# Convolution tables made in parts between the first token steps, and a projection put ahead of a transpose

## The diff under test

- The tables' chain on VectorE is cut into functions. They are called between the moments and the normalization of chunks 0 and 1, behind chunk 2 (`output_weights`) and in chunk 3 (`lag_column`).
- The chain's first part waits only for `lr_li` and `steps`, which are loaded first, and no longer for all small loads; the load of `mirror` is dropped.
- Tokens and pieces of chunks 0 to 4 are queued ahead of the store of the lag values; the 12 `hankel` loads come in fours behind chunks 5, 6 and 7 (before: four at once, then pairs behind chunks 2 to 5).
- TensorE does the projection of chunk n-1 between the first and the second transposes of chunk n (before: behind both), and the products of the tables in step 2.
- ScalarE does the decay and the sines in step 0, and keeps the turned tables in step 3.

```diff
@@ SyncE
-            load(lr_li[:, :], a["lr_li"])
-            load(steps[:, :], a["steps"])
...
-            load(m["mirror"][:, :], a["mirror"])
...
-            for n in range(2):
+            sp.dma_start(lr_li[:, :], a["lr_li"]).then_inc(steps_in, 16)
+            sp.dma_start(steps[:, :], a["steps"]).then_inc(steps_in, 16)
+            load_x(0)
...
+            load_piece(0)
+            for n in range(1, TABLE_CHUNKS + 3):
                 load_x(n)
                 load_piece(n)
             sp.wait_ge(table_ready, LAGS)
             sp.dma_start(m["lags"], gz[:, :]).then_inc(gz_stored, 16)
             sp.wait_ge(gz_stored, 16)
-            for g in range(LAG_SLOTS):
-                load_hankel(sp, m, g)
-            for n in range(2, CHUNKS):
+            for n in range(TABLE_CHUNKS + 3, CHUNKS):
                 load_x(n)
                 load_piece(n)
-                if n < 6:
-                    for g in range(2 * n, 2 * n + 2):
-                        load_hankel(sp, m, g)
+                for g in range(4 * (n - TABLE_CHUNKS - 3), 4 * (n - TABLE_CHUNKS - 3) + 4):
+                    load_hankel(sp, m, g)
+            for g in range(4 * (CHUNKS - TABLE_CHUNKS - 3), LAGS_AHEAD):
+                load_hankel(sp, m, g)
@@ ScalarE
+            nc.scalar.preload_act_table_set(EXP_AND_LN)
+            act.wait_ge(table_ready, EPS_MADE)
             for n in range(CHUNKS + 3):
                 if n < CHUNKS:
                     scale(n)
+                if n == 0:
+                    decay_and_waves()
+                    act.wait_ge(loaded, 16 * N_LOADS)
+                if n == TABLE_CHUNKS + 1:
+                    keep_turned()
                 if 1 <= n < CHUNKS + 1:
                     evict(n - 1)
...
@@ TensorE
             def turn_rows(n):
                 now(pe, x_normed, n)
...
                 last.then_inc(turned.sem, 1)
+
+            def turn_renormed(n):
                 now(pe, x_renormed, n)
...
                     turn_rows(n)
                 if n >= 1:
                     project(n - 1)
+                if n == TABLE_CHUNKS:
+                    table_products()
+                if n < CHUNKS:
+                    turn_renormed(n)
@@ VectorE
-            dve.wait_ge(loaded, 16 * N_LOADS)
-            link(v.memset(m["cols"][:, 11:12], EPS))
...
-            for n in range(CHUNKS + 2):
+            v.memset(m["cols"][:, 11:12], EPS).then_inc(table_ready, 1)
+            exponents()
+            turns_per_step()
+            moments_of_x(0)
+            phases()
+            norm_x(0)
+            begin_series()
+            terms(9, 6)
+            moments_of_x(1)
+            powers()
+            norm_x(1)
+            terms(5, 2)
+            gains()
+            for n in range(2, CHUNKS + 2):
                 if n < CHUNKS:
                     moments_of_x(n)
-                if n >= 2:
-                    moments_of_d(n - 2)
+                if n == TABLE_CHUNKS + 1:
+                    lag_column()
+                moments_of_d(n - 2)
                 if n < CHUNKS:
                     norm_x(n)
-                if n >= 2:
-                    offset_d(n - 2)
+                offset_d(n - 2)
+                if n == TABLE_CHUNKS:
+                    output_weights()
```

More of the change, by code:

```diff
@@ L123, in dss_and_windows_and_decay @@
             sb("ACC", [P, KT, TOKENS])
-            sb("mirror", [P, P])
             sb("U", [P, TILES, P])
@@ L184, in stage_tables_and_tokens @@
         S, E = m["S"], m["E"]
+        steps_in = sem("tb_steps_in")
         loaded = sem("tb_loaded")
@@ L188, in stage_tables_and_tokens @@
         table_ready = sem("tb_table_ready")
-        LAM, PHASES, WEIGHTS, LAGS = 1, 3, 4, 5
+        EPS_MADE, LAM, PHASES, WEIGHTS, LAGS = 1, 2, 4, 5, 6
         waves = sem("tb_waves")
@@ L193, in stage_tables_and_tokens @@
         gz_stored = sem("tb_gz_stored")
-        N_LOADS = 10
+        N_LOADS = 7
+        TABLE_CHUNKS = 2
         xin = sb("tk_x", [P, 2, SUB, DIM])
@@ L246, in _ @@
             col = m["cols"]
-            load(lr_li[:, :], a["lr_li"])
-            load(steps[:, :], a["steps"])
-            load(CRn[:, :], a["CR"])
-            load(CIn[:, :], a["CI"])
-            load(m["ident"][:, :], a["ident"])
-            load(m["mirror"][:, :], a["mirror"])
[L253 to L256, removed]
             def load_x(n):
@@ L264, in load_piece @@
                 sp.dma_start(whole[:, n % 2, :, :], gate_pieces[:, 2 * n:2 * n + 2, 0:GATE_PIECE]).then_inc(rows_in[n % 2].sem, 16)
-            for n in range(2):
+            sp.dma_start(lr_li[:, :], a["lr_li"]).then_inc(steps_in, 16)
+            sp.dma_start(steps[:, :], a["steps"]).then_inc(steps_in, 16)
+            load_x(0)
+            load(col[:, 0:7], a["cols"])
+            load(m["ident"][:, :], a["ident"])
+            load(m["Wdin"][:, :, :], a["Wdin"].rearrange("(k p) n -> p k n", p=P))
+            load(CRn[:, :], a["CR"])
+            load(CIn[:, :], a["CI"])
+            load(m["n2"][:, 0, :], a["n2_w"].rearrange("(o n) -> o n", o=1).to_broadcast([P, P]))
+            load(m["n2"][:, 1, :], a["n2_b"].rearrange("(o n) -> o n", o=1).to_broadcast([P, P]))
+            load_piece(0)
+            for n in range(1, TABLE_CHUNKS + 3):
                 load_x(n)
@@ L271, in _, with decay_and_waves, keep_turned @@
             sp.wait_ge(gz_stored, 16)
-            for g in range(LAG_SLOTS):
-                load_hankel(sp, m, g)
-            for n in range(2, CHUNKS):
+            for n in range(TABLE_CHUNKS + 3, CHUNKS):
                 load_x(n)
                 load_piece(n)
-                if n < 6:
-                    for g in range(2 * n, 2 * n + 2):
-                        load_hankel(sp, m, g)
+                for g in range(4 * (n - TABLE_CHUNKS - 3), 4 * (n - TABLE_CHUNKS - 3) + 4):
+                    load_hankel(sp, m, g)
+            for g in range(4 * (CHUNKS - TABLE_CHUNKS - 3), LAGS_AHEAD):
+                load_hankel(sp, m, g)
         @block.scalar
         def _(act):
[L283 to L288, removed]
-            f = nc.scalar.activation
-            f(E[:, :, :], ps[:, 7, 0:2 * P].rearrange("p (r n) -> p r n", r=2), ACT.Copy)
-            nc.scalar.preload_act_table_set(EXP_AND_LN)
+            f = nc.scalar.activation
+            def decay_and_waves():
+                act.wait_ge(steps_in, 2 * 16)
+                act.wait_ge(table_ready, LAM)
+                f(mag[:, :], steps[:, :], ACT.Exp, scale=lam[:, 0:1]).then_inc(waves, 1)
+                act.wait_ge(table_ready, PHASES)
+                f(trig[:, 0, :], ph[:, 0, :], ACT.Sin, scale=TURN).then_inc(waves, 1)
+                f(trig[:, 1, :], ph[:, 1, :], ACT.Sin, scale=TURN).then_inc(waves, 1)
+                nc.scalar.preload_act_table_set(EXP_AND_LN)
+            def keep_turned():
+                act.wait_ge(tables_turned, 4)
+                f(E[:, :, :], ps[:, 7, 0:2 * P].rearrange("p (r n) -> p r n", r=2), ACT.Copy)
             def part(n, at):
@@ L358, in _, with table_products @@
             pe.wait_ge(loaded, 16 * N_LOADS)
[L359 to L366, removed]
+            nc.tensor.transpose(ps[:, 6, P:2 * P], CRn[:, :], m["ident"][:, :]).then_inc(tables_turned, 1)
+            nc.tensor.transpose(ps[:, 6, 2 * P:3 * P], CIn[:, :], m["ident"][:, :]).then_inc(tables_turned, 1)
+            def table_products():
+                pe.wait_ge(table_ready, WEIGHTS)
+                nc.tensor.matmul(ps[:, 6, 0:P], m["Cr"][:, :], S[:, 0, P:2 * P], start=True, stop=False)
+                nc.tensor.matmul(ps[:, 6, 0:P], nCi[:, :], S[:, 1, P:2 * P], start=False, stop=True).then_inc(lag_values, 1)
+                nc.tensor.transpose(ps[:, 7, 0:P], S[:, 0, P:2 * P], m["ident"][:, :]).then_inc(tables_turned, 1)
+                nc.tensor.transpose(ps[:, 7, P:2 * P], S[:, 1, P:2 * P], m["ident"][:, :]).then_inc(tables_turned, 1)
             def turn_rows(n):
@@ L423, in _ @@
[L423 to L429, removed]
@@ L430, in _ @@
-            v.tensor_scalar(w[:, 39:40], lam[:, 0:1], 1.0, None, ALU.mult).then_inc(table_ready, 1)
-            li = lam[:, 1:2]
[L433 to L467, removed]
@@ L468, in _ @@
-            link(v.tensor_scalar(m["nPi"][:, :], S[:, 1, 0:P], -1.0, None, ALU.mult))
+            li = lam[:, 1:2]
             zr, zi = lam[:, 0:1], lam[:, 1:2]
             size, small, zc, sw, acc, t2 = w[:, 17:18], w[:, 18:19], w[:, 19:21], w[:, 21:23], w[:, 23:25], w[:, 25:27]
-            link(v.scalar_tensor_tensor(size, zr, -1.0, zi, ALU.mult, ALU.max))
-            link(v.tensor_scalar(small, size, 0.5, None, ALU.is_lt))
-            link(v.tensor_scalar(zc, lam, small, None, ALU.mult))
@@ L475, in _ @@
[L475 to L480, removed]
-                factorial //= kk
-                link(v.tensor_scalar(t2[:, 0:1], acc[:, 1:2], sw[:, 0:1], None, ALU.mult))
-                link(v.tensor_scalar(t2[:, 1:2], acc[:, 0:1], sw[:, 1:2], None, ALU.mult))
```

(117 more changed lines are left out.)

18 lines of the change are left out of this document (removed).

## What the kernel has to compute

```python
def _ln(x, w, b):
    m = x.mean(-1, keepdims=True)
    v = ((x - m) ** 2).mean(-1, keepdims=True)
    return (x - m) * jax.lax.rsqrt(v + 1e-05) * w + b

def _dss(x, n2_w, n2_b, LR, LI, CR, CI, D):       # L tokens x 128 channels
    xn = _ln(x, n2_w, n2_b)
    Lam = (-jnp.exp(LR) + 1j * jnp.exp(LI))
    S = jnp.exp(Lam[:, None] * t[None, :])
    Cc = (CR + 1j * CI) * ((jnp.exp(Lam) - 1.0) / Lam)
    K = jnp.einsum('hn,nl->lh', Cc, S).real
    y = <causal convolution of xn with K>          # by FFT in the reference
    return y + D * xn

xn0 = _layernorm(tokens)                           # 4096 x 256
x = _ln(xn0, n1_w, n1_b)
d = _dss(x @ Wdin, n2_w, n2_b, LR, LI, CR, CI, D)
out = ((d @ Wgate) * (x @ Wxg)) @ Wout + bout + xn0
```

## Where the time went without the edit

| what | value |
|---|---|
| median of 3 runs | 2115.6 us (2111.72 to 2119.14) |
| profiled execution, its own time | 2117.89 us |
| its span in the trace | 2116.1 us |
| TensorE (PE) busy | 1808.2 us (85%) |
| VectorE (DVE) busy | 1263.9 us (60%) |
| ScalarE (ACT) busy | 1122.7 us (53%) |
| GpSimd (POOL) busy | 564.1 us (27%) |
| busy tenths of PE in the first three of 40 slices | 1, 6, 5 |
| granted clock of TensorE, mean | 0.954 |

### Profiler output for the unedited kernel

The page is one execution under the profiler, slowest core; times in us unless marked ns, Lnnn a source line. Parts: engine busy times, 40 slices in busy tenths (PEclk is TensorE's granted clock), DMA queues, the critical chain, the costliest instruction groups (busy, mean ns, idle before and its releaser), DMA issues. The chain is left out here.

```text
span 2116.1 us, 33052 instructions
## 1 busy us (share of the span) xinstructions
PE 1808.2 (85%) x10178; PEld 941.6 (44%) x10296; DVE 1263.9 (60%) x2781; ACT 1122.7 (53%) x2440; POOL 564.1 (27%) x799
## 2 busy tenths in 40 slices
PE   1659999869999998999989989999899999857886
PEld 1544444325445444354453544535445354324555
DVE  5435354255765757557566576665765656337986
ACT  2723343346555565555655556556555565326674
POOL 0425665512413224132231321412313123200000
PEclk9779999979999999999999999999999999968998
DMA  3631212141120210202212221020110200030110
GB/s 90 173 111 51 77 59 86 61 87 30 32 53 6 59 40 20 59 0 59 52 39 50 73 50 40 20 59 16 43 40 20 59 20 20 1 103 25 64 41 30
DMA packets 74765, 106.82 MB, mean 50 GB/s; under 512 B 8528, under 2 KB 50384, under 8 KB 74448
## 3 DMA queue, kind: packets, MB, share of 16 engines
q1 hardware_dynamic: 74704, 106.08, 19.5%
HBM read 57.59 MB, written 14.90 MB: 34 GB/s over the span
## 5 line engine op out<-in xcount | busy, mean ns | idle before, releaser
L1866 POOL TENSOR_SCALAR norm_work<-norm_work,inv_sums 128x256 f32<-128x256 f32 x512 | 239.9, 482 | 329.1 <-DVE inv_sums L1594 329.1
L1875 POOL TENSOR_TENSOR wide<-hidden,wide 128x512 bf16<-128x512 f32 x96 | 113.9, 1193 | 643.4 <-ACT wide L1804 643.4
L1766 ACT ACTIVATE norm_work<-masked_ahead,neg_top 128x256 f32<-128x256 f32 x352 | 174.8, 498 | 113.8 <-DVE neg_top L1586 112.5
L94 PE MATMUL banks<-oT,layer_parts 128*128 128x512 bf16 (+1 forms) x495 | 189.7, 383 | 35.7 <-DVE hidden L1656 30.1
L1327 PE MATMUL banks<-ident,norm_work 128*128 128x128 f32 x1024 | 168.9, 288 | 48.1 <-POOL norm_work L1866 28.1
L95 PE MATMUL banks<-oT,layer_parts 128*128 128x512 bf16 (+1 forms) x497 | 189.4, 381 | 13.6 <-DVE hidden L1656 11.9
L96 PE MATMUL banks<-oT,layer_parts 128*128 128x512 bf16 (+1 forms) x497 | 189.4, 381 | 0.8
L1586 DVE CUSTOM_DVE_ANT_0 masked_ahead<-banks,mask 128x256 f32<-128x256 f32 x340 | 128.2, 418 | 67.0 <-PE banks L1310 58.6
L1343 PE MATMUL banks<-wide,V 128*64 128x128 f32 x2048 | 166.6, 287 | 0.0
L1310 PE MATMUL banks<-kT,q_hat 64*128 64x256 f32 x1024 | 156.1, 415 | 6.2 <-DVE kT L1538 6.2
L1327 PEld LDWEIGHTS banks<-ident,norm_work 128*128 128x128 f32 x1024 | 110.4, 142 | 113.3 <-POOL norm_work L1866 75.9
(11 more groups left out here) (325 smaller groups left out, 3829.7 us busy)
## 6 DMA issues: line engine op xcount, KB each, us to landing
halves_swapped<-raw SPq DMA_DIRECT2D x256, 128.0 KB, 2.3
rope<-in_rope SPq DMA_DIRECT2D x64, 256.0 KB, 5.0
whole_layer<-in_weights SPq DMA_DIRECT2D x16, 523.0 KB, 5.7
next_layer<-apart SPq DMA_DIRECT2D x16, 261.5 KB, 4.4
tk_x<-in_x SPq DMA_DIRECT2D x8, 512.0 KB, 5.0
hankel<-lags SPq DMA_DIRECT2D x8, 512.0 KB, 6.2
layer_parts<-lags SPq DMA_DIRECT2D x8, 512.0 KB, 7.0
gate_branch<-ACC SPq DMA_DIRECT2D x8, 512.0 KB, 3.2
```

What stands on the lines that cost most here:

```text
L94: nc.tensor.matmul(out, w(HI), x(HI), start=start, stop=False)
L1766: f(probs[:, u % (DEEP + 1), e, :], masked(u, e), ACT.Exp, scale=-1.0, bias=neg_top[:, u % DEEP, e:e + 1], accum_out=sums[:, w, h:h + 1]). ...
L1866: g.tensor_scalar(probs[:, u % (DEEP + 1), e, :], probs[:, u % (DEEP + 1), e, :], inv_sums[:, w, 2 * p + e:2 * p + e + 1], 1.0, ALU.mult, ...
L1875: g.tensor_tensor(hh[0:rows, LO, j, :], hidden[0:rows, j % 2, :], hh[0:rows, HI, j, :], ALU.subtract)\
```

## Expected

No engine was taken as full: VectorE's table chain, then a serial loop of 8.7 us steps, bound the stage. Gains of 22 + 4.5 - 3, about 24 us, gave 2092 us, with 2084 to 2101 in 8 cases of 10.

## On the chip

Faster: a run takes 1.1% less time than it did.

The changed kernel takes 2091.62 us (median of 4 runs, 2090.81 to 2093.79), beside 2116.52 us for the kernel before in the same comparison: ratio 0.9887, 95% interval 0.9867 to 0.9906. That is 24.9 us between the two medians and about 24 by the ratio. The profiled execution has a span of 2092.0 us, against 2116.1 before. Busy times hardly move (the work is the same); what moves is when it is done.

What follows compares the result with a forecast made beforehand.

Steps and rivals of the forecast that it cites:

- Tables and first chunks in one row on VectorE: On VectorE up to chunk 3: chain starts near 3.5 us, its waits filled with chunks 0 to 2; about 22 us gained.
- Projection ahead of the second transposes: In the steps after chunk 3: ScalarE sets a step of about 7.5 us instead of 8.7; 4 to 5 us gained.
- 3 us off for the lag blocks: In the loads ahead of chunks 6 and 7: blocks in fours make about 13 us a step; 3, perhaps 6 us lost.
- The way to a slower kernel: At chunks 6 and 7: loads hold each up by 15 us, ending near 2122 us; chance of a slower kernel 0.02.

## Review

### Why the prediction was right

The change makes the kernel faster because VectorE reaches the fourth chunk of tokens (chunk 3) 22.3 us earlier, at 48.69 instead of 70.99 us, out of 24.1 us in the span. Its chain of table operations starts 6.15 us earlier, and of 18.5 us of waits between that start and chunk 3 all but 1.5 are gone. That the tables no longer stand ahead of all tokens is only a part of this: with all tables ahead again, and the early start, the new loads and the new order kept, chunk 3 came at 53.45 and the kernel took 2097.61 us, 6.1 more than the changed one and 16.0 less than the kernel before beside it.

- *Tables and first chunks in one row on VectorE.* The forecast added up the chain and the tokens' work from 3.5 us and came to 49 us for chunk 3. It is 48.69, and the engine is indeed full up to there: with the chain's start put back by 6 us, chunk 3 came at 54.61 (2095.62 us), and with 20 small operations moved to GpSimd at 44.74 (2084.18 us). That the sum fits within 1 us is partly luck. The 3.5 us stood on no row (measured: 3.64), and the 17 us for the tokens were too many: VectorE's rows in the kernel before give 14.4 us for them up to chunk 3, which makes 46; waits of 1.5 us and some longer rows made up the rest. And the forecast had the waits filled by the tables' new place alone; with the tables ahead of all tokens VectorE waited 6.5 us on that way, so 12 of the 17 us were gone without it, with the early loads and the new order on TensorE.
- *Projection ahead of the second transposes.* The forecast was a step of 7.5 us set by ScalarE, worth 4 to 5 us. The steps in which ScalarE waited for nothing took 7.42 and 7.43 us, with ScalarE busy for 7.3 of them, and the way from chunk 3 to chunk 7 became 4.35 us shorter; in a second trace of the changed kernel, in which TensorE's clock held ScalarE up for 1.07 us, 3.1 us shorter. With the projection put back the kernel took 2097.18 us, 5.7 us more than the changed one; done alone in the old kernel it gave 4.4 us. Part of that is TensorE's clock: with the projection last, its gaps lie inside a step, and the four steps ran at a granted clock of 0.70, against 0.89 and 0.84 in the two traces of the changed kernel and 0.80 in the kernel before.
- *3 us off for the lag blocks, which are loaded in fours ahead of the tokens of chunks 6 and 7.* This step failed. VectorE did wait, 1.63 and 3.40 us, but ScalarE, which sets the step, only 1.50 us in all for loads, and in the second trace not at all. With the blocks loaded later and the waits gone the kernel took 2092.0 and 2093.19 us against 2091.46. So the term was worth nothing that the runs can tell. In its place the trace has a tail behind chunk 7 that is 2.7 us longer; 1.7 of that is the last projection, which ran from 87.93 to 91.71 at a granted clock of 0.50 (1.2 GHz) after a wait of 2.60 us and took 3.78 us instead of 2.05. It is no fixed cost: the second trace of the changed kernel has 2.05 us there and a tail of 16.55 us, as before (16.37). One term was too large and another was missing, and that the sum stayed at 24 us is luck.
- *The way to a slower kernel*, lag blocks holding chunks 6 and 7 for 15 us each, did not come near. With six blocks instead of four ahead of each of these chunks, VectorE's waits were 3.91 and 7.84 us, and the kernel took 2096.84 us, 5.4 more (2 to 9 by the single executions).

What the parts are worth by themselves does not add up to the whole. The changed kernel with the old order of the projection is 16.4 us faster than the kernel before, and the order alone gives 4.4: 20.8 of 22.6 us in these comparisons. Within the 16.4 us, putting the late start back costs 4.2 us and putting the tables ahead of the tokens 6.1; the new order of the loads alone gave nothing. Some 6 us of the 16.4 belong to no part by itself. The runs show where they lie: the loads and the order help each other between chunk 0 and chunk 3. That way took 26.5 us in the kernel before, 27.2 with the new loads alone, 23.2 with the new order alone, and 19.0 with both (and the early start) while the tables stood ahead of all tokens. The reason can be read from the waits at chunk 2: in the old kernel the wait of 5.14 us for its loads, which stood behind four lag blocks, and the wait for the projection lie beside each other, and whoever takes one away is left with the other. With the loads early VectorE waited 7.19 us there for the projection; with the projection ahead it waited 5.10 us for the loads; with both it waited 0.48 and 1.24. TensorE's clock had a share in it (0.81 before, 0.75 and 0.85 with one part, 1.00 with both), and how large that is stays open.

### What to carry to other kernels

A long chain of small dependent operations is best priced as the time that its engine cannot give to others: start the chain on the two inputs that it needs, list the engine's waits from there to the first full step, and ask of each what ends it. Here 17 of 22 us were such waits, and only some 5 of them needed the tables to move between the tokens. Two waits that lie beside each other have to be taken away together; one at a time gave 0 and 4.4 us here. Once that engine is full, moving links of the chain to an idle engine, even a slower one, can pay nearly in full: here 4.0 us at chunk 3 of 4.7 expected. A visible wait for a load is no cost until it exceeds the slack of the engine that sets the step: look at that engine's own gaps before mending the loads.

### What the runs showed of the hardware

- The order of the same instructions on TensorE went with its granted clock. In the four steps from chunk 3 to chunk 7, with transposes, projection and transposes in one piece, the same 128 instructions kept TensorE busy for 18.2 to 21.1 us at a granted clock of 0.77 to 0.89 (eleven traces); with a wait inside the step and the projection last, for 22.1 to 24.8 us at 0.70 to 0.80 (three traces). The clock moved between 0.50 (1.2 GHz) and 1.00 (2.4 GHz) within these steps. It also differs between two traces of one kernel, 0.89 and 0.84, so one trace is no measure of it.
- Small operations on GpSimd are slower than on VectorE, but not by much: one of 128x1 took 0.30 us there and 0.21 on VectorE, an addition or subtraction of two tiles of 128x2 took 0.20 and 0.16, and a link of the chain about 0.36 (25 from 8.30 to 17.18) against 0.24. The Trainium skill, page "GPSIMD Engine Reference", section 4.1 (Engine selection), gives elementwise work to VectorE because GpSimd is about 2 times slower with two inputs. The rows show less than that for tiles this small, 1.25 times (0.20 against 0.16 us), and with VectorE full and GpSimd idle the slower engine was the better place: the kernel took 2084.18 us against 2091.46.
- The part of the kernel behind the first two stages, in which not one instruction was changed, took from 1967.7 to 1974.1 us in the profiled executions of these kernels. A span of one execution cannot tell apart changes of a few us; the marks inside the stage can.
